# A four-layer kernel on one core: the first layer's end reordered and shared by two engines, last-layer biases moved out of VectorE's run loop

## The chip, the core and the metric

The kernel runs on 1 core of one Trainium2 chip. The metric is the device time of one execution in microseconds (us). All arithmetic is in 32-bit floats. The engines are named by what the profile calls them: PE is TensorE's matrix multiplication (PEld its weight load), DVE is VectorE, ACT is ScalarE, POOL is GpSimd and SP is SyncE, which only issues transfers here. A name with a q behind it (DVEq) is the engine's instruction queue.

## The reference

x has 32 batches of 32 rows of 128 numbers, so 1024 rows, which are 8 tiles of 128 rows. Four layers follow one another, each steered by a number per batch:

```python
# L0: down (128->32), gelu, the batch's own 32x32 expert, up, residual, layer norm
hidden = gelu(x @ down_W.T + down_b)
hidden = where(valid, hidden @ expert_W[i0].T + expert_b[i0], hidden) + domain_emb[i0]
x = layernorm(hidden @ up_W.T + up_b + x) * g0 + be0
# L1: one of 8 experts, 128 -> 512 -> 128, residual, layer norm
h = gelu(x @ Wi[i1] + bi[i1])
x = layernorm(h @ Wo[i1] + bo[i1] + x) * gamma[i1] + beta[i1]
# L2: one of three branches by i2 (two have two products, one has three), residual, layer norm
x = layernorm(x + branch(x, i2)) * g2 + be2
# L3: rotation of neighbouring pairs of numbers by theta and phi of the batch
```

## The kernel before, in words

Every engine has its own list of instructions, written out by hand, and waits for the others with semaphores (`wait_ge` and `then_inc`). Within an engine the order of the list is the order of execution. A helper `then` on VectorE and GpSimd lets the engine wait for its own last instruction.

**First layer.** x is transposed by TensorE (L444), copied from PSUM to `xT` by ScalarE (L656), in halves of 512 columns. GpSimd adds the up bias to give `xbT` (`add_up_bias`, L1106). TensorE multiplies `xbT` by a centring matrix (`center_x`, L481), which takes the mean off the residual, and adds the expert's output through a block-diagonal up matrix `up_diag` (L506, one product of 512 columns for each half of `hid2`). The experts are picked by one-hot rows (`pick`, 48 rows) times the table `ew` (48 rows), L451, and the biases by L495; the picked matrices stand block by block in `w_diag`, and `expert_project` (L486) uses them. VectorE adds the expert's bias (`add_bias`, L848). The eight tiles form two groups, `GROUPS_0 = ((0, 2, 4, 6), (1, 3, 5, 7))`. For each group ScalarE sums the squares (L685), GpSimd takes the root (`rstd_of`, L1133), VectorE scales group 0 to `z0` (L895) and ScalarE group 1 (L698), TensorE transposes (L526), and VectorE (L899) and ScalarE (L702) write the result with gain and offset to `x1T`. `keep_warm` (L437) are products of zeros that hold TensorE busy in waits.

**Sorting.** On VectorE the batches are sorted by their expert of the second layer. The result is 14 windows of 4 batches with one expert each (`win`: four columns of `x1T`, the expert and the place of the result). `cw`, `e_w`, `s_w` and `starts` (L855 to L865) give the windows' experts and starts, `rank` and `perm` (L872, L873) the order, and L520 the columns, which VectorE writes into `win` at L889.

**Run loop**, w from 0 to 13. GpSimd gathers the four batches of a window (`gather`, L1158), up to four windows ahead. TensorE does `up` (L539) of window w, `down` (L549 and L552) of window w-1 and the transpose back (`backT`, L560) of window w-3. ScalarE does the gelu (L712). VectorE's list for window w is `residual(w)` (L921), `norm_stats(w-1)` (L926, L927), `scatter(w-3)` (L941), in windows 5, 6 and 7 one step of `last_biases` (L907 or L909), the load of the next window's expert and place into registers (`window_block`, shown as TENSOR_LOAD at L315) and `normalize(w-1)` (L934). Between L927 and L934 GpSimd adds a constant (vpe, L1166) and takes the root (L1167).

**Behind the loop** come the branches of the third layer on all of x (L589 to L610), its layer norm, the rotation and the stores. `last_b`, the bias of each batch's branch, is read there by `add_last_bias` (L947).

SyncE issues all large loads in one list. It loads the windows' Wi (L389) when it has come to them and `win_ready` is set.

Of the kernel before, what the change touches and what calls it, by code (L numbers as in the profile page):

```python
# [27 lines left out]
i32 = mybir.dt.int32  # L28
# [5 lines left out]
P = 128  # L34
B, S, D = 32, 32, 128
NT = B * S // P
BT = P // S
# [15 lines left out]
L0_WAITS = (2, 4)  # L53
# [15 lines left out]
GROUPS_0 = ((0, 2, 4, 6), (1, 3, 5, 7))  # L69
# [4 lines left out]
L0_BANK = (4, 5)  # L74
Z0T_BANK = (0, 1)
# [11 lines left out]
def conditional_layers(nc, x, idx_domain, idx_expert, idx_cond, theta, phi,  # L87
# [5 lines left out]
    with ctx:  # L93
# [69 lines left out]
        win = sb("win", [1, NW * WROW], i32)  # L163
        order_i = sb("order_i", [1, B], i32)
# [22 lines left out]
        last_b = sb("last_b", [P, B])  # L187
        warm = sb("warm", [1, 4])
        mhalf = sb("mhalf", [P, NG])
        squares = sb("squares", [P, NT, D])  # L190
        sumsq = sb("sumsq", [P, NT])
        rstd = sb("rstd", [P, NT])
# [56 lines left out]
        xT_psum, xT_ready = sem("xT_psum"), sem("xT_ready")  # L249
# [7 lines left out]
        z0_ready = [sem(f"z0_ready{i}") for i in range(2)]  # L257
# [43 lines left out]
        def z0T(t):  # L301

            return group_tile(GROUPS_0, Z0T_BANK, t)

        def tile2(t):

            return group_tile(GROUPS_2, LAST_BANK, t)

# [17 lines left out]
        def window_block(engine, w):  # L326

            e, start = win_values(engine, w, BT, 2, TOK)
            return nc.s_assert_within(
                e, 0, E1 - 1, skip_runtime_bounds_check_because="clamped to the last expert on chip"), start  # L330
# [98 lines left out]
        def _(pe):  # L429
# [24 lines left out]
            def down_project(h):  # L454
                pe.wait_ge(xT_ready, h + 1)
# [22 lines left out]
            def center_x(h):  # L478
                pe.wait_ge(xb_ready, h + 1)
                for t in range(h * HALF, (h + 1) * HALF):  # L480
                    T.matmul(tile0(t), xbT[:, t * P:(t + 1) * P], center[:, :], start=(t < 2), stop=False,  # L481
                             skip_group_check=True)
# [6 lines left out]

            pe.wait_ge(center_ready, 1)  # L490
            pe.wait_ge(wgT_ready, 2)
            center_x(0)
            pe.wait_ge(ld_eb, 32)
            for n in range(2):
                last = T.matmul(bank[1][:, 0:A], picked[n], eb[:, n, :], start=(n == 0), stop=(n == 1))  # L495
# [4 lines left out]
            center_x(1)  # L500
            expert_project(1)

            pe.wait_ge(up_diag_ready, NG)
            for h in range(2):
                pe.wait_ge(hid2_ready, h + 1)
                T.matmul(bank[L0_BANK[h]][:, :], hid2[:, h * P:(h + 1) * P], up_diag.rearrange("p g d -> p (g d)"),  # L506
                         start=False, stop=True, skip_group_check=True).then_inc(o0_psum, 1)
# [730 lines left out]
```

## Time and profile before

| | us |
|---|---|
| median of 3 runs | 81.63 |
| lowest, highest | 81.4, 86.83 |
| the profiled execution | 81.63 |
| its span, first to last instruction | 79.9 |

| engine | busy us | share of the span |
|---|---|---|
| PE | 68.8 | 86% |
| PEld | 58.1 | 73% |
| DVE | 47.6 | 60% |
| ACT | 46.4 | 58% |
| POOL | 42.4 | 53% |

The first layer lasts until the first `up` product at 23.5 us, the run loop until about 58 us, and the rest is the third layer, the rotation and the stores. The chain that ended last is followed back from the last instruction, at each step to what released it or to the instruction ahead of it on its engine. A timeline row gives the start, the time, the instruction, its operands and shapes, and in brackets how long the engine was idle before it and what ended that.

### The profile page before, as it was taken

What the parts mean: (1) busy time and instruction counts of PE and PEld (TensorE: products, weight loads), DVE (VectorE), ACT (ScalarE), POOL (GpSimd) and SP (SyncE); (2) the same over time, 40 slices, a digit from 0 to 9 for tenths busy, and PEclk for the clock granted to TensorE, in tenths of its full rate; (3) what the DMA queues carried; (4) which work ended last, traced back from release to release, by engine and by line L of the source; (5) the groups of instructions that cost most, each with busy time, mean ns of one, the idle gap of its engine ahead of it and who ended that gap; (6) DMA issues with size and microseconds to landing.
All of it is one profiled execution on the core that took longest, in us unless ns stands there. A gap on an engine that the chain in (4) does not pass through costs nothing.

```text
span 79.9 us, 2091 instructions
## 1 busy us (share of the span) xinstructions
PE 68.8 (86%) x486; PEld 58.1 (73%) x486; DVE 47.6 (60%) x174; ACT 46.4 (58%) x155; POOL 42.4 (53%) x139
## 2 busy tenths in 40 slices
PE   4999999995769999999988999999999999994000
PEld 4955779754769999999878999887334889993000
DVE  4783813873531145666766665666799049697930
ACT  0332369795599555777664464553545488977500
POOL 5930386018537177666445666433384038588770
PEclk9999999999999999999999999999999999999965
DMA  0790699957821647363443321000000000011132
GB/s 1 162 184 12 162 325 289 277 135 221 285 60 23 169 149 148 123 147 132 124 122 131 140 77 54 12 0 0 0 0 0 0 8 0 0 30 53 33 81 66
DMA packets 7939, 7.86 MB, mean 98 GB/s; under 512 B 2006, under 2 KB 5048, under 8 KB 7928
## 3 DMA queue, kind: packets, MB, share of 16 engines
q1 hardware_dynamic: 7172, 7.38, 33.2%
q10 hardware_dynamic: 660, 0.16, 1.1%
q0 software_dynamic: 96, 0.20, 0.8%
q8 instruction: 4, 0.07, 0.3%
q14 instruction: 7, 0.06, 0.2%
HBM read 7.21 MB, written 0.52 MB: 97 GB/s over the span
## 4 chain that ended last, share of the span: by engine, by line
PE 61%; DVE 14%; POOL 8%; issue 7%; ACT 4%; POOLq 2%; DVEq 1%; ACTq 0%
PE bank L552 11%; PE bank L539 11%; PE bank L437 7%; PE bank L589 3%; PE bank L444 3%; PE bank L451 3%; PE bank L481 3%; POOL xs L1158 2%; PE bank L486 2%; PE bank L549 2%; PE bank L506 2%; DVE xrT L921 2%; DVE y_b L1017 2%; POOL rstd L1167 2%; DVE z L1006 2%
## 5 line engine op out<-in xcount | busy, mean ns | idle before, releaser
L712 ACT ACTIVATE hT<-bank,vecT 128x128 f32<-128x128 f32 x56 | 16.0, 367 | 10.9 <-PE bank L539 10.9
L539 PE MATMUL bank<-xs,wi_st 128*128 128x128 f32 x112 | 14.9, 277 | 0.6 <-POOL xs L1158 0.6
L552 PE MATMUL bank<-wo,hT 128*128 x112 | 15.0, 277 | 0.0
L539 PEld LDWEIGHTS bank<-xs,wi_st 128*128 128x128 f32 x112 | 13.6, 191 | 0.8 <-issue 0.8
L552 PEld LDWEIGHTS bank<-wo,hT 128*128 128x128 f32 x112 | 13.6, 192 | 0.0
L934 DVE TENSOR_SCALAR z<-bank,mv,rstd 128x128 f32<-128x128 f32 x14 | 5.7, 410 | 8.3 <-PE bank L560 5.2
L1133 POOL TENSOR_TENSOR rstd<-sumsq,mhalf 128x2 f32<-128x2 f32 (+2 forms) x7 | 5.3, 756 | 10.1 <-ACT squares L685 10.1
L1158 POOL COPY xs<-x1T 128x32 f32 x54 | 8.9, 211 | 2.9 <-ACT x1T L702 1.9
L744 ACT ACTIVATE h<-bank,vecT 128x512 f32<-128x512 f32 (+1 forms) x13 | 7.5, 588 | 4.9 <-PE bank L589 3.3
L1166 POOL TENSOR_SCALAR vpe<-mv 128x1 f32<-128x1 f32 x14 | 3.1, 221 | 13.1 <-DVE mv L927 13.1
L1167 POOL TENSOR_TENSOR rstd<-vpe,mhalf 128x1 f32<-128x1 f32 x14 | 7.9, 565 | 1.2
L437 PE MATMUL bank<-busy 128*128 128x128 f32 x42 | 7.4, 337 | 1.1 <-DVE busy L800 1.1
L589 PE MATMUL bank<-x2T,w 128*128 128x512 f32 (+1 forms) x20 | 7.8, 508 | 0.0
L437 PEld LDWEIGHTS bank<-busy 128*128 128x128 f32 x42 | 6.8, 246 | 1.1 <-DVE busy L800 1.1
L685 ACT ACTIVATE squares<-bank,root_eps 128x128 f32<-128x128 f32 x16 | 5.6, 368 | 2.4 <-PE bank L610 1.7
L941 DVE TENSOR_SCALAR x2T<-bank,vecT 128x128 f32 x14 | 5.7, 409 | 1.7 <-issue 0.2
L926 DVE BATCH_NORM_STATS2 st<-bank 128x6 f32<-128x128 f32 x14 | 4.1, 292 | 2.8 <-PE bank L552 2.8
L549 PE MATMUL bank<-ident,xrT 128*128 128x128 f32 x14 | 4.3, 305 | 0.7 <-DVE xrT L921 0.6
L589 PEld LDWEIGHTS bank<-x2T,w 128*128 128x128 f32 x20 | 3.5, 190 | 1.7 <-issue 1.0
L921 DVE TENSOR_SCALAR xrT<-xs,vecT 128x128 f32<-128x128 f32 x14 | 3.9, 280 | 1.1 <-POOL xs L1158 0.9
L755 ACT ACTIVATE y_a<-z,trig 128x64 f32<-128x64 f32 x14 | 3.9, 344 | 1.0 <-DVE z L1006 1.0
L1175 POOL TENSOR_TENSOR h<-h,holds 128x512 f32<-128x512 f32 (+1 forms) x4 | 3.9, 993 | 0.9 <-ACT h L744 0.6
(178 smaller groups left out, 130.7 us busy)
## 6 DMA issues: line engine op xcount, KB each, us to landing
wi_st<-in_L_cond_Wi SPq DMA_DIRECT2D x14, 256.0 KB, 2.9
x_tok<-in_x SPq DMA_DIRECT2D x2, 256.0 KB, 4.1
out_x<-y SPq DMA_DIRECT2D x15, 16.0 KB, 1.4
w<-in_L_cond_w_sr SPq DMA_DIRECT2D x1, 128.0 KB, 3.6
w2s<-in_L_cond_w_sr SPq DMA_DIRECT2D x1, 128.0 KB, 2.9
out_x<-y ACTq DMA_DIRECT2D x5, 16.0 KB, 1.7
ew<-in_L_cond_expert_W ACTq DMA_DIRECT2D x1, 64.0 KB, 3.2
up_rows<-in_L_cond_up_W SPq DMA_DIRECT2D x1, 64.0 KB, 4.0
```

What stands on the lines that cost most here:

```text
L437: T.matmul(bank[b][:, 0:P], busy[:, :], busy[:, :], start=True, stop=True)
L539: last = T.matmul(up_chunk(w, c), wi_st[:, w % 3, c * P:(c + 1) * P], xs[:, w % NXS, :], start=True, stop=True)
L549: T.matmul(o, xrT[:, w % 2, :], ident[:, :], start=True, stop=False, is_transpose=True)
L552: last = T.matmul(o, hT[:, w % 2, c * P:(c + 1) * P], wo[:, bass.ds(e, 1), c, :], start=False, stop=(c == NC1 - 1))
L589: T.matmul(bank[L2_BANK[h, k]][:, cols[0]:cols[1]], w1[:, k, :], x2T[:, h * HC + cols[0]:h * HC + cols[1]], start=True, stop=True).then_in ...
L685: last = V.activation(squares[:, t, :], tile(t), ACT.Square, scale=D ** -0.5, bias=root_eps[:, 0:1], accum_out=sumsq[:, t:t + 1])
L712: last = V.activation(hT[:, w % 2, c * P:(c + 1) * P], up_chunk(w, c), ACT.Gelu, bias=vecT[:, bass.ds(e * NC1 + (R_BI + c), 1)])
L744: V.activation(dst, bank[L2_BANK[h, k]][:, cols], ACT.Gelu, bias=vecT[:, r:r + 1]).then_inc(l2_gelu, 1)
L934: V.tensor_scalar(z1[:, w % LAG, :], bank[6 + w % 2][:, 0:D], mv1[:, w % 2, 0:1], rstd1[:, w % 2, 0:1], ALU.subtract, ALU.mult).then_inc(z ...
L941: V.tensor_scalar(x2T[:, bass.ds(c, P)], bank[w % 2][:, 0:P], vecT[:, bass.ds(e + R_G1, 1)], vecT[:, bass.ds(e + R_BE1, 1)], ALU.mult, ALU ...
L1158: last = V.tensor_copy(xs[:, w % NXS, j * S:(j + 1) * S], x1T[:, bass.ds(c, S)])
L1167: V.tensor_tensor(rstd1[:, w % 2, :], vpe1[:, w % 2, :], mhalf[:, 0:1], ALU.pow).then_inc(rstd1_ready, 1)
```

## The change

- ScalarE copies only the second half of `xT`; VectorE copies the first, between its two transposes of the picked weights. `xT_ready` becomes two semaphores.
- The first layer's groups become three: tiles 0, 2, 4, 6; tiles 5, 7; tiles 1, 3, with PSUM banks of their own. The second L506 product becomes two of 256 columns. TensorE's list is reordered: the first group is centred and finished, then the sorting products follow, then expert_project(1) with tiles 5 and 7, L520, the last two products, and `keep_warm(6)` comes behind them.
- ScalarE takes the squares of the first group and of tiles 1 and 3 and scales all six to `z0`; VectorE does tiles 5 and 7 with bn_stats and bn_aggr, and scales them. Both write two pairs of tiles of `x1T`. The constant of the norm is added by a step of its own (`vpe`) on GpSimd or VectorE. The second root covers four tiles.
- `up_diag` is built by GpSimd and no longer by ScalarE. The gelu table is loaded before the squares. GpSimd computes the angles ahead of `add_up_bias(1)`; `hold_r` and `spread` come behind the gathers of windows 0 and 1.
- VectorE's window sums stand ahead of the bias transposes, and experts and starts go into a second small tile `win_b`. In the run loop VectorE loads the two windows' registers at once, in odd windows (`window_blocks`), and before the loop those of windows 0 and 1, ahead of the first scaling.
- The steps of `last_biases` move to GpSimd's windows 4 to 8, as three products and two sums.
- `pick`, `ew` and the picks are written with the slice `[0:NE]`; NE is 48 before and after.

```diff
-GROUPS_0 = ((0, 2, 4, 6), (1, 3, 5, 7))
+GROUPS_0 = ((0, 2, 4, 6), (5, 7), (1, 3))
-L0_BANK = (4, 5)
-Z0T_BANK = (0, 1)
+L0_BANK = (4, 3, 5)
+Z0T_BANK = {0: 0, 4: 7, 5: 1, 1: 4}
...
+        def window_blocks(engine, w):
+            values = nc.values_load_multi_w_load_instructions(
+                win_b[0:1, 2 * w:2 * w + 4], engines=[engine], min_val=0, max_val=TOK,
...
@@ TensorE @@
-            center_x(0)
+            center_x(GROUPS_0[0])
...
             expert_project(0)
-            center_x(1)
-            expert_project(1)
-            pe.wait_ge(up_diag_ready, NG)
-            for h in range(2):
-                pe.wait_ge(hid2_ready, h + 1)
-                T.matmul(bank[L0_BANK[h]][:, :], hid2[:, h * P:(h + 1) * P], up_diag..., start=False, stop=True)
+            center_x(GROUPS_0[2])
             T.transpose(bank[6][:, 2 * P:2 * P + R_NR], vec_rows[:, :], ident[0:R_NR, 0:R_NR])
+            pe.wait_ge(up_diag_ready, 1)
+            pe.wait_ge(hid2_ready, 1)
+            T.matmul(bank[L0_BANK[0]][:, :], hid2[:, 0:P], up_all, start=False, stop=True).then_inc(o0_psum, 1)
...
-            keep_warm(6, 2)
+            expert_project(1)
+            center_x(GROUPS_0[1])
             pe.wait_ge(slot_ready, 1)
             T.matmul(bank[7][0:1, P:P + NW * BT], order_c[:, :], c_slot...).then_inc(cols_psum, 1)
+            pe.wait_ge(hid2_ready, 2)
+            for g, cols in ((1, slice(2 * D, 4 * D)), (2, slice(0, 2 * D))):
+                T.matmul(bank[L0_BANK[g]][:, 0:2 * D], hid2[:, P:2 * P], up_all[:, cols], ...).then_inc(o0_psum, 1)
+            keep_warm(6, 2)
+            pe.wait_ge(cols_ready, 1)
...
@@ ScalarE @@
+            squares_0(0)
             act.wait_ge(small_psum, 2)
             V.copy(sines_r[:, :], bank[6][0:B, 3 * P:3 * P + 8]).then_inc(sines_r_ready, 1)
             V.copy(vecT[:, 0:R_NR], bank[6][:, 2 * P:2 * P + R_NR]).then_inc(small_ready, 1)
+            squares_0(2)
+            scale_0(0, 1)
+            scale_0(2, 2)
...
+            for t, ready in ((0, 1), (1, 3)):
+                act.wait_ge(z0T_psum, ready)
+                dst, src = x1_pair(t)
+                last = V.activation(dst, src, ACT.Identity, bias=..., scale=...)
-            V.activation(warm[:, 2:3], warm[:, 3:4], ACT.Gelu)
...
@@ VectorE @@
+            transpose_weights(0)
+            dve.wait_ge(xT_psum, 1)
+            V.tensor_copy(xT[:, 0:HC], bank[0][:, :]).then_inc(xT_ready[0], 1)
+            transpose_weights(1)
...
+            dve.wait_ge(o0_psum, 2)
+            for n, t in enumerate(GROUPS_0[1]):
+                last = V.bn_stats(st0[:, n, :], tile0(t))
...
+            V.tensor_scalar(vpe[:, 5::2], mv0[:, :, 1], EPS02, None, ALU.add)
+            dve.wait_ge(sumsq_ready, L0_SUMS)
+            V.tensor_scalar(vpe[:, 1:5:2], sumsq[:, 1:5:2], 1.0 / D, EPS02, ALU.mult, ALU.add).then_inc(vpe_ready, 1)
+            cols = window_columns(ENG.DVE, 0, rest)
+            blocks = window_blocks(ENG.DVE, 0)
+            dve.wait_ge(rstd_ready, 2)
...
-                if 5 <= w < 8:
-                    last_biases(w - 5)
-                if w + 1 < NW:
-                    blocks.append(window_block(ENG.DVE, w + 1))
+                if w % 2 and w + 1 < NW:
+                    blocks += window_blocks(ENG.DVE, w + 1)
...
@@ GpSimd @@
             add_up_bias(0)
-            add_up_bias(1)
...
             last.then_inc(angles_ready, 1)
+            add_up_bias(1)
...
+            for g in range(NG):
+                then(V.tensor_scalar(up_diag[g * A:(g + 1) * A, g, :], upT[g * A:(g + 1) * A, :],
+                                     up_mean[g * A:(g + 1) * A, 0:1], 1.0, ALU.add, ALU.mult))
...
+            pool.wait_ge(sumsq_ready, 1)
+            then(V.tensor_scalar(vpe[:, 0::2], sumsq[:, 0::2], 1.0 / D, EPS02, ALU.mult, ALU.add))
+            V.tensor_tensor(rstd[:, 0::2], vpe[:, 0::2], mhalf[:, :], ALU.pow).then_inc(rstd_ready, 1)
+            pool.wait_ge(cols_ready, 1)
+            first = window_columns(ENG.Pool, 0, range(BT // 2))
+            pool.wait_ge(vpe_ready, 1)
+            V.tensor_tensor(rstd[:, 1::2], vpe[:, 1::2], mhalf[:, :], ALU.pow).then_inc(rstd_ready, 1)
...
                 if w + NXS < NW:
                     gather(w + NXS)
+                if 4 <= w < 7:
+                    c = w - 4
+                    then(V.tensor_scalar(bias_of[:, c, :], holds[:, c, :], vecT[:, R_LAST + c:R_LAST + c + 1], 1.0,
+                                         ALU.mult, ALU.mult))
+                if w == 7:
+                    then(V.tensor_tensor(last_b[:, :], bias_of[:, 0, :], bias_of[:, 1, :], ALU.add))
+                if w == 8:
+                    V.tensor_tensor(last_b[:, :], last_b[:, :], bias_of[:, 2, :], ALU.add).then_inc(last_b_ready, 1)
```

## Rows read from the trace of the kernel before

**Rows 1.** The page: TensorE clock granted, in 40 equal slices of the span

```profile
PEclk9999999999999999999999999999999999999965
```

**Rows 2.** Chain that ended last, first layer: start us, us, engine, tile, line

```profile
10.62 1.09 PE bank L481 x8
...
12.27 1.01 PE bank L486 x8
...
15.06 1.80 PE bank L506 x4
...
17.41 1.53 PE bank L437 x12
18.95 0.20 PE bank L520 x2
...
19.30 1.12 DVE z L895 x4
...
21.12 0.45 PE bank L437 x4
...
22.10 0.79 ACT x1T L702
...
23.52 2.14 PE bank L539 x16
```

**Rows 3.** Timeline of GpSimd, first layer: start us, us, instruction, shapes, idle before

```profile
7.87 0.69 POOL L1106 TENSOR_SCALAR xbT<-xT,up_col 128x512 f32<-128x512 f32 x1 [3.19 <-ACT xT L656]
...
10.60 0.17 POOL L1114 COPY ang<-bat 32x2 f32<-32x2 f32 x1
...
12.72 0.18 POOL L1125 CAST cond<-cond_i 32x1 f32<-32x1 int32 x1
...
19.08 1.02 POOL L1133 TENSOR_TENSOR rstd<-sumsq,mhalf 128x4 f32<-128x4 f32 x1 [0.27 <-ACT squares L685]
20.08 0.81 POOL L1141 TENSOR_SCALAR hold_r<-perm,hold_b 32x32 f32<-32x32 f32 x3
```

**Rows 4.** Timeline of ScalarE, first layer

```profile
11.93 1.67 ACT L672 ACTIVATE up_diag<-upT,up_mean 32x128 f32<-32x128 f32 x4
13.62 1.28 ACT L675 ACT_TABLE_LOAD   x1
...
16.10 0.37 ACT L685 ACTIVATE squares<-bank,root_eps 128x128 f32<-128x128 f32 x1 [0.70 <-PE bank L506]
...
17.48 0.38 ACT L685 ACTIVATE squares<-bank,root_eps 128x128 f32<-128x128 f32 x1
...
20.13 1.14 ACT L698 ACTIVATE z<-bank,rstd 128x128 f32<-128x128 f32 x4 [0.99 <-POOL rstd L1133]
```

**Rows 5.** Timeline of VectorE in the run loop

```profile
35.61 0.41 DVE L934 TENSOR_SCALAR z<-bank,mv,rstd 128x128 f32<-128x128 f32 x1 [0.51 <-PE bank L560]
...
37.11 0.23 DVE L907 TENSOR_SCALAR last_b<-holds,vecT 128x32 f32<-128x32 f32 x1
38.05 0.41 DVE L934 TENSOR_SCALAR z<-bank,mv,rstd 128x128 f32<-128x128 f32 x1 [0.72 <-PE bank L560]
...
45.07 0.41 DVE L934 TENSOR_SCALAR z<-bank,mv,rstd 128x128 f32<-128x128 f32 x1 [0.51 <-PE bank L560]
...
47.16 0.41 DVE L934 TENSOR_SCALAR z<-bank,mv,rstd 128x128 f32<-128x128 f32 x1 [0.51 <-PE bank L560]
```

**Rows 6.** Timeline of GpSimd in the run loop

```profile
36.73 0.22 POOL L1166 TENSOR_SCALAR vpe<-mv 128x1 f32<-128x1 f32 x1 [0.61 <-DVE mv L927]
...
37.55 0.65 POOL L1158 COPY xs<-x1T 128x32 f32 x4
```

**Rows 7.** Register loads of L315: ns min/median/max; VectorE from 37.3 to 46.7, then whole run

```profile
L315 DVEq TENSOR_LOAD <-win x5: 522/525/526, 37.4 to 46.3; - x5
...
L315 POOLq TENSOR_LOAD <-win x14: 316/319/725, 19.4 to 48.5; - x14
L315 PEldq TENSOR_LOAD <-win x14: 299/303/491, 21.4 to 50.9; - x14
```

More of the change, by code:

```diff
@@ L301, in z0T, with x1_pair @@
         def z0T(t):
-            return group_tile(GROUPS_0, Z0T_BANK, t)
+            first = [t, t - 2][t in (2, 6, 7, 3)]
+            return tiles(Z0T_BANK[first])[:, (t - first) // 2, :]
         def tile2(t):
             return group_tile(GROUPS_2, LAST_BANK, t)
+        def x1_pair(t):
+            view = x1T.rearrange("p (j h c) -> p j h c", h=2, c=P)
+            return view[:, t // 2:t // 2 + 2, t % 2, :], tiles(Z0T_BANK[t])[:, 0:2, :]
         def up_chunk(w, c):
@@ L324, in window_expert @@
             return win_values(engine, w, BT, 1, E1 - 1)[0]
[L326 to L330, printed above, removed]
+        def window_blocks(engine, w):
+            values = nc.values_load_multi_w_load_instructions(
+                win_b[0:1, 2 * w:2 * w + 4], engines=[engine], min_val=0, max_val=TOK,
+                skip_runtime_bounds_check_because="computed on chip, clamped to the last expert and to the junk columns")[1]
+            return [(nc.s_assert_within(values[2 * i], 0, E1 - 1,
+                                        skip_runtime_bounds_check_because="clamped to the last expert on chip"),
+                     values[2 * i + 1]) for i in range(2)]
         def tile_rows(engine, t, rows):
@@ L476, in _, with center_x @@
             down_project(1)
[L478 to L481, printed above, removed]
+            def center_x(tiles_of):
+                for t in tiles_of:
+                    pe.wait_ge(xb_ready, t // HALF + 1)
+                    T.matmul(tile0(t), xbT[:, t * P:(t + 1) * P], center[:, :], start=(t in (0, 1, 5)), stop=False,
                              skip_group_check=True)
@@ L747, in l2_squares @@
                 act.wait_ge(last_psum, g + 1)
-                sum_squares(GROUPS_2[g], tile2)
+                for t in GROUPS_2[g]:
+                    last = V.activation(squares[:, t, :], tile2(t), ACT.Square, scale=D ** -0.5,
+                                        bias=root_eps[:, 0:1], accum_out=sumsq[:, t:t + 1])
+                last.then_inc(sumsq_ready, 1)
             def l2_cosines(g):
@@ L1133, in rstd_of, with gather @@
                 V.tensor_tensor(rstd[:, ts], sumsq[:, ts], mhalf[:, 0:len(group)], ALU.pow).then_inc(rstd_ready, 1)
-            for g, group in enumerate(GROUPS_0):
-                rstd_of(g, group)
+            pool.wait_ge(sumsq_ready, 1)
[5 more added lines that the diff above has]
+            V.tensor_tensor(rstd[:, 1::2], vpe[:, 1::2], mhalf[:, :], ALU.pow).then_inc(rstd_ready, 1)
+            def gather(w):
+                own = range(BT // 2 if w == 0 else BT)
+                cols = first if w == 0 else window_columns(ENG.Pool, w, own)
+                if w == 0:
+                    pool.wait_ge(x1_ready, 2)
+                if w >= NXS:
+                    pool.wait_ge(up_done, 2 * (w - NXS + 1))
+                    pool.wait_ge(xr_ready, w - NXS + 1)
+                for j, c in zip(own, cols):
+                    last = V.tensor_copy(xs[:, w % NXS, j * S:(j + 1) * S], x1T[:, bass.ds(c, S)])
+                last.then_inc(xs_ready, 1)
+            gather(0)
+            gather(1)
             pool.wait_ge(perm_ready, 1)
```

174 lines of the change are left out of this document (84 added, 90 removed).

## The prediction, made before the change was measured

> **What bounds the kernel now.** I read the page first: the granted TensorE clock stands at its upper level in every slice but the last two, which lie behind the last matmul [rows 1]. So no stage in question is slow for the clock, and I went on to the chain that ended last, in order of time, and to the timelines of single engines. Two stretches matter.
>
> First layer. The chain is TensorE from 10.62 on (centring, picks of the biases, expert products, the two L506 products), then 12 idle matmuls of keep_warm at 17.41, then the column matmul L520 that VectorE waits for, then z (19.30), transposes, and x1T on ScalarE, which ends at 22.89; the first `up` matmul starts at 23.52, 0.63 later [rows 2]. A second path ends at the same place: squares on ScalarE, the second root on GpSimd (19.08 to 20.10) [rows 3], four z on ScalarE (20.13 to 21.27) [rows 4], four transposes, x1T. That second path is the one to beat.
>
> Run loop. The starts of VectorE's L934 show the pitch: 2.09 us from 45.07 to 47.16, but 2.44 from 35.61 to 38.05, and 9.46 for the four windows from 35.61 to 45.07 [rows 5]. Four windows at 2.09 are 8.36, so three windows lost 1.10 together. These are the windows with `last_biases`: its first product stands at 37.11 and ends at 37.34 [rows 5], the register load queued behind it starts at 37.4 and takes 0.53, to 37.93 [rows 7], and z starts 0.12 later. The root it needs was issued behind the vpe of 36.73 and is over when the gather starts, near 37.6 [rows 6]. So in these windows VectorE's own queue (product, wait, load) ends last, and in the others the circle of statistics, vpe, root and z does (0.97 from vpe to z where nothing else is in the way: 35.61 to 37.7 is again 2.09).
>
> **The change part by part.** The profiled execution took 81.63 us with a span of 79.9; 1.73 lies around it, and its time is also the median of the runs, so the sum is made against both.
>
> *Nothing changes in the picks.* `pick`, `ew` and `eb` have NE = 48 rows before and after; the slices [0:NE] name what was there. Zero.
>
> *xT's first half to VectorE.* 512 columns cost ScalarE 0.79 with two vector operands [rows 2] and GpSimd 0.69 [rows 3]; for VectorE I take the same and put xT[0] 0.15 later than before (bounds 0 and 0.3). VectorE waits for TensorE there anyway, and TensorE's down_project comes only just before 10.62, so the one reader that feels it is GpSimd's add_up_bias(0).
>
> *Angles ahead of add_up_bias(1).* The angle steps took 10.60 to 12.72, that is 2.12, and began as add_up_bias(1) ended. add_up_bias(0) stood at 7.87 with 0.69 [rows 3]; with the 0.15 it ends at 8.7, the angles at 10.8, add_up_bias(1) at 11.5, where both halves were there by 10.6 before. TensorE reaches tile 4 of the new first group at 10.62 + two of the four tiles of the 1.09 = 11.17 [rows 2] and stands until about 11.55, which is 0.38. Bounds: nothing if the chain is a third quicker, 0.7 if VectorE's copies to w_diag, which now run beside it, slow GpSimd.
>
> *up_diag to GpSimd.* Four products of 32x128. Between hold_r (0.27 each for 32 columns, 0.81 for three) and xbT (0.69 for 512) [rows 3] one costs 0.34, with the wait after each 0.42, so 1.7 from 11.55: ready at 13.3, and TensorE asks at about 14.4 (below). Even at 0.6 each with its wait it is hidden; cover 1.1. ScalarE loses the four of 1.67 [rows 4]; the Sin table loads at 11.93 instead of 13.62, the Gelu table (1.28, as the row shows) follows the sines and ends at about 15.1, before the squares can start. The Gelu load behind x1T disappears; it stood beside `up`, hence zero.
>
> *TensorE's order.* First group: 10.62 + six center tiles 1.63 + picks of the biases 0.56 (12.27 less 10.62 and 1.09) + expert_project(0) 1.01 + transposed vectors 0.2 (part of the 0.55 between 16.86 and 17.41) + half of 1.80 + the stall 0.38 = 15.3 for o0_psum 1, against 15.96 before. Then all the rest: the work between 10.62 and 17.41 is 6.79 and L520 is 0.20 [rows 2]; with the stall the last product ends at 10.62 + 6.79 + 0.20 + 0.38 = 18.0 (16.86 before). keep_warm follows (1.53), to 19.5.
>
> *ScalarE.* Four squares take 1.38 (16.10 to 17.48) [rows 4]: 15.4 to 16.8. Tiles 1 and 3 wait for the last product: 18.1 to 18.9. The first group is scaled at 18.95 to 20.1 (four z 1.14) [rows 4]; its root (a vpe of 0.22 as in [rows 6], a root of 1.02 as at 19.08) is ready at 18.4, no wait.
>
> *Second root.* The squares end at 18.9, vpe on VectorE 19.2, root of four columns 1.02 more [rows 3]: 20.3, against 20.10 before. VectorE's early loads of registers (two, at 0.53 or a little more each [rows 7]) run from 19.15 to 20.4 and just fit. Then z is shared: two tiles each, 0.57, to 21.0, where four took until 21.27. TensorE had the first group's transposes at 20.2 to 20.85, stands 0.45 in keep_warm [rows 2], and turns the last four tiles at 21.3 to 21.75 (0.45 between the keep_warm and x1T). x1T for two tiles costs about 0.57 (0.79 for four [rows 2], less 256 columns), so it ends at 22.4 instead of 22.89. **Front: 0.5 gained.** `up`(0) starts at 22.4 + 0.63 = 23.0.
>
> *GpSimd behind it.* hold_r and spread (0.81 + 0.29) move behind gather(1). `up`(1) starts when gather(1) is done, and both `up` end 2.14 after the first begins [rows 2], so `up`(1) alone (half of it, 1.07) covers hold_r's 0.81, and the transpose and the product that follow cover spread. Gathers 2 and 3 come 1.1 later relative to `up`, but a whole `down` and more stands ahead of their readers. Zero; without that cover up to 0.3.
>
> *Windows 5 to 7.* last_biases leaves VectorE: 3 x (2.46 - 2.09) = **1.1 gained**. On GpSimd one product of 128x32 with its wait, about 0.35 (0.27 as hold_r, 0.08 for the wait), stands behind the gather that ends at 38.2; the next vpe is then due at 36.73 + 2.09 = 38.82 [rows 6], so it is hidden with 0.25 to spare. If it took 0.7 the loss would be 0.1 per window.
>
> *Loads of four registers.* VectorE now loads two windows at once in every odd window. GpSimd's loads of four values take 0.32, TensorE's of one value 0.30 [rows 7]: the count does not show. So 0.53 stays 0.53. In a window without a product ahead it starts at 46.3 and ends at 46.8 [rows 7], with z at 47.16 [rows 5] and 0.12 between: 0.2 to spare. Upper bound: the length of two loads, 1.05, which is 0.3 late. I take zero. The Trainium skill, Runtime: NRT & Kernel Launch, Instruction fetch mechanics, prices a register load at about 0.2 us per register even in bulk; by that the four would cost 0.4 more than the two, 0.2 late per odd window, and over six such windows 1.2 of the gain would go. The rows of GpSimd and TensorE speak against it.
>
> *win_ready earlier.* The Wi loads are issued only once SyncE has sent its earlier ones, so they do not move.
>
> Sum: 79.9 - 0.5 - 1.1 = 78.3, and with the 1.73 around it **80.0 us**. The second and third layer behind the loop are the same and move with it.
>
> **Rivals.**
> - *Front gives nothing.* If the stall on xb is 0.7, or if the second root is 0.3 later because GpSimd's register load is in its way, x1T ends near 22.9: 79.9 - 1.1 + 1.73 = 80.5. For it: the second root comes later than before even in my sum. Against: only two tiles hang on it per engine.
> - *Loop gives nothing.* GpSimd is in the circle; if its new product with its wait takes about 1.0 instead of 0.35 (0.25 of spare and 0.37 to lose), or the root is held up, VectorE waits for the root instead: 79.9 - 0.5 + 1.73 = 81.1.
> - *The wide load counts.* Two loads' length, 0.3 late in six odd windows: 80.0 + 1.8 = 81.8; at a length between, about 80.9. What speaks against it are the equal loads of other engines; for it, that VectorE's own is longer than all of them. This is where the skill's rule above leads.
> - *Everything fits.* No stall on xb (0.4 more), and keep_warm not in the way of the last four tiles (0.3, from 21.3 to the 21.0 at which their z are done): 79.3. For it: both are small terms of my own sum that other work may swallow. Against: both stand in TensorE's list as it is written.
> - *Slower: the clock falls.* TensorE's waits move (11.2, 19.5 to 20.2, before `up`). If the granted clock fell to 1.2 GHz during one, the 2.0 us of work per window would be 4.0 at that level (an estimate: half the clock), so one window cancels the gain and two make it slower: 82.0 and up, 84 for two. Against: the longest wait before, 1.3 us in front of the transposes, left the clock at its upper level [rows 1], and every new one is shorter.
>
> **How the numbers follow.** The forecast, 80.0 (79.5 to 80.6), has 0.5; front nothing 0.18; loop nothing 0.10; wide load 0.09; everything fits 0.10; clock 0.03. The likeliest is 80.0. From 79.3 to 81.2 leaves about 2 in 10 outside. A measurement of this kernel tells 2% from no change, and 2% faster is at 80.0, right on the forecast: half of the forecast's 0.5 lies under it, all of "everything fits" and a little of the front's, together 0.42 for faster; the clock and some mishap of the wide load's upper bound give 0.04 for slower; 0.54 stays.
>
> **What would show it.** Right: L934's pitch is 2.1 in all windows from the third on; x1T ends at 22.3 to 22.6; a gap of about 0.4 before the third centred tile; no table load after 16. Wrong: VectorE's z waiting for the root in windows 5 to 7 at a pitch over 2.2; register loads on VectorE over 0.8 for four values; the second root ending after 20.7; up_diag being what the first large product waits for.

## The result, and the profile after

| | before | after |
|---|---|---|
| median of 12 executions, us | 81.63 | 84.76 |
| lowest, highest | 81.4, 86.91 | 80.77, 85.33 |
| the profiled execution | 81.63 | 81.10 |
| its span | 79.9 | 79.3 |
| after over before | | 0.9924 (0.9897 to 0.995) |

5 of the 12 executions of the kernel before and 10 of the 12 after took 82.9 us or more; the medians contain these, and the ratio, like every ratio below, leaves them out. By the ratio the change gains 0.76%, or 0.6 us, and the two profiled executions differ by 0.53. I had forecast 1.6.

The clock on the page of the kernel after, as in [rows 1]:

```profile
PEclk9999999999999999999999999999999999999995
```

No stage of it is slow for the clock. So the times of the two profiled executions can be laid beside each other, in three stretches, cut at the first `up` product and at the last z of the run loop:

| stretch | before | after | difference | forecast |
|---|---|---|---|---|
| to the first `up` | 23.52 | 24.06 | +0.54 | -0.5 |
| from there to the last z (L934, now L969) | 34.50 | 33.46 | -1.04 | -1.1 |
| the rest | 21.88 | 21.78 | -0.10 | 0 |

The loop gave what was forecast. The first layer gave a loss in place of a gain. First its chain, as in [rows 2], after:

```profile
12.23 0.71 PE bank L498 x4
...
15.24 1.05 PE bank L524 x2
...
16.65 1.01 PE bank L503 x8
...
18.37 1.07 PE bank L541 x4
...
19.47 0.63 ACT squares L702 x4
20.09 1.04 ACT z L708 x4
...
21.27 0.63 PE bank L549 x4
21.90 0.45 PE bank L454 x4
22.34 0.45 PE bank L549 x4
...
24.06 2.02 PE bank L562 x16
```

On TensorE's timeline the first of these rows shows the wait in front of the third centred tile:

```profile
12.23 0.71 PE L498 MATMUL bank<-center,xbT 128*128 128x128 f32 x4 [0.69 <-POOL xbT L1135]
```

Half of the +0.54 was there before any changed work could act. The transposes of x follow the first pick of the expert weights; on TensorE's timeline they begin here in the kernel before:

```profile
5.92 1.16 PE L444 MATMUL bank<-ident,x_tok 128*128 128x128 f32 x8
```

and here after:

```profile
6.20 1.16 PE L461 MATMUL bank<-ident,x_tok 128*128 128x128 f32 x8
```

That is 0.28 later, and the experiment that leaves the whole first layer as it was (e1 below) had its first `up` 0.30 later too (23.82), while one with the new first layer (e4) began these transposes at 5.91. From those transposes to the first `up` it takes 17.60 before, 17.59 in e1, f1 and g2 (below), which have the old order of the first layer, and 17.86 after. So the changed first layer costs 0.26 by itself, and where I set a time of after beside the forecast I take 0.28 off.

What came out otherwise stands in the other engines' timelines. GpSimd, as in [rows 3]:

```profile
8.26 0.69 POOL L1135 TENSOR_SCALAR xbT<-xT,up_col 128x512 f32<-128x512 f32 x1 [3.62 <-DVE xT L858]
...
9.73 0.35 POOL L1144 TENSOR_SCALAR turns<-turns 32x4 f32<-32x4 f32 x1
10.16 0.29 POOL L1146 TENSOR_SCALAR whole<-turns 32x4 f32<-32x4 f32 x1
...
11.12 0.27 POOL L1147 TENSOR_TENSOR ang<-ang,whole 32x4 f32<-32x4 f32 x1
11.48 0.69 POOL L1135 TENSOR_SCALAR xbT<-xT,up_col 128x512 f32<-128x512 f32 x1
12.38 1.75 POOL L1156 TENSOR_SCALAR up_diag<-upT,up_mean 32x128 f32<-32x128 f32 x4 [0.20 <-POOL xbT L1135]
...
20.37 1.02 POOL L1177 TENSOR_TENSOR rstd<-vpe,mhalf 128x4 f32<-128x4 f32 x1 [1.41 <-DVE vpe L929]
```

add_up_bias(0) at 8.26 (7.98 less the shift) is where I put it (8.0). The angle steps last from 8.91 to 11.48, 2.57 instead of 2.12. up_diag is ready at 14.2 and TensorE asks for it at 15.24, so it is hidden as forecast. VectorE's work beside the angles:

```profile
9.19 1.17 DVE L863 COPY w_diag<-wgT 32x256 f32<-32x256 f32 x3
...
11.65 0.56 DVE L875 TENSOR_SCALAR win<-e_w 1x14 int32<-1x14 f32 x1
```

The second of these is an operation on 14 numbers that takes 0.56, where its neighbours take 0.15 to 0.19; it ends as GpSimd's xbT (11.48 and 0.69) does. ScalarE, as in [rows 4]:

```profile
14.00 1.28 ACT L697 ACT_TABLE_LOAD   x1
...
16.33 0.28 ACT L702 ACTIVATE squares<-bank 128x128 f32<-128x128 f32 x1 [0.83 <-PE bank L524]
...
19.47 0.28 ACT L702 ACTIVATE squares<-bank 128x128 f32<-128x128 f32 x1 [1.85 <-PE bank L541]
```

The table load ends at 15.28, before the squares, as forecast. The squares of the first group now start 0.25 to 0.27 apart and take 0.28, against 0.37 in [rows 4].

The run loop on VectorE, as in [rows 5]. For windows 5 to 7 z is 2.15 or 2.16 apart (two rows of it), for window 8 2.20 (44.60 to 46.80), and in the first window after the moved steps 2.09 again (48.89):

```profile
38.13 0.41 DVE L969 TENSOR_SCALAR z<-bank,mv,rstd 128x128 f32<-128x128 f32 x1 [0.51 <-PE bank L583]
...
40.28 0.41 DVE L969 TENSOR_SCALAR z<-bank,mv,rstd 128x128 f32<-128x128 f32 x1 [0.57 <-POOL rstd L1206]
```

GpSimd beside it, as in [rows 6], and the statistics of VectorE that its vpe waits for:

```profile
38.63 0.28 POOL L1214 TENSOR_SCALAR bias_of<-holds,vecT 128x32 f32<-128x32 f32 x1
39.31 0.22 POOL L1205 TENSOR_SCALAR vpe<-mv 128x1 f32<-128x1 f32 x1 [0.40 <-DVE mv L962]
```

```profile
38.97 0.18 DVE L962 BATCH_NORM_AGGREGATE mv<-st 128x2 f32<-128x6 f32 x1
```

VectorE's register loads, now of four values, as in [rows 7]:

```profile
L342 DVEq TENSOR_LOAD <-win_b x7: 340/342/352, 21.0 to 50.2; - x7
```

VectorE's load of four values takes 342 ns where its load of two took 525 [rows 7]. I had taken 0.53 for it, and its rival 0.8 and more.

### The profile page after: what moved, and what is told of

The parts are those of the page before. It is cut to its first block, busy times and chain, and to the rows that moved or that the text cites. A ratio compares the mean times of both kernels' runs of the same rounds, so it can differ in the third digit from the quotient of the medians.

```text
span 79.3 us, 2102 instructions
## 1 busy us (share of the span) xinstructions
PE 69.4 (87%) x488; PEld 58.8 (74%) x488; DVE 49.3 (62%) x178; ACT 44.0 (55%) x149; POOL 45.6 (57%) x149
## 4 chain that ended last, share of the span: by engine, by line
PE 67%; DVE 9%; POOL 9%; issue 5%; ACT 5%; DVEq 1%; POOLq 0%
PE bank L562 16%; PE bank L575 15%; PE bank L454 5%; PE bank L612 3%; PE bank L572 3%; PE bank L503 3%; PE bank L498 2%; PE bank L583 2%; POOL xbT L1135 2%; PE bank L468 2%; DVE y_b L1046 2%; DVE z L1035 2%; PE bank L617 2%; PE bank L618 2%; POOL rstd L1206 1%
## 5 line engine op out<-in xcount | busy, mean ns | idle before, releaser
L969 DVE TENSOR_SCALAR z<-bank,mv,rstd 128x128 f32<-128x128 f32 x14 | 5.7, 410 | 8.6 <-POOL rstd L1206 6.5
L1169 POOL TENSOR_TENSOR rstd<-sumsq,mhalf 128x2 f32<-128x2 f32 (+1 forms) x5 | 3.2, 645 | 5.7 <-ACT squares L769 5.7
L1028 DVE TENSOR_TENSOR u<-bank,g2r 128x128 f32<-128x128 f32 x8 | 1.9, 285 | 3.9 <-ACT squares L769 3.0
```

The source lines that it names most:

```text
L969: V.tensor_scalar(z1[:, w % LAG, :], bank[6 + w % 2][:, 0:D], mv1[:, w % 2, 0:1], rstd1[:, w % 2, 0:1], ALU.subtract, ALU.mult).then_inc(z ...
```

## The experiments

The kernels of one group (e, f, g) ran on the same chip as the kernel before. The ratio is over the kernel before, as above. "Front" is from the start of x's transposes to the first `up`, "loop" from there to the last z, both from the profiled execution; a dash stands where matmuls of the first layer took about twice their time in that execution, so that its front can't be laid beside these. In the loop the granted clock stood at its upper level in all of them.

| run | ratio (interval) | front | loop |
|---|---|---|---|
| before | 1 | 17.60 | 34.50 |
| after | 0.9924 (0.9897 to 0.995) | 17.86 | 33.46 |
| e1_loop_only | 0.989 (0.9856 to 0.9925) | 17.59 | 33.41 |
| e2_front_only | 0.9937 (0.9886 to 0.9988) | - | 33.49 |
| e3_split_angles | 0.9861 (0.9811 to 0.9912) | - | 33.70 |
| e4_no_wdiag | one execution, 80.56 us | 17.66 | 33.44 |
| f1_loads_only | 0.99 (0.9853 to 0.9947) | 17.59 | 33.65 |
| f2_late_biases | none, lowest 81.12 us | - | 33.30 |
| f3_split_nowait | 0.9876 (0.9823 to 0.9929) | 17.27 | 33.73 |
| f4_two_value | one execution, 85.30 us | - | 33.51 |
| g1_nowait | not comparable, lowest 84.49 us | - | 33.09 |
| g2_old_front | 0.9829 (0.9783 to 0.9875) | 17.59 | 33.18 |
| g3_old_front_short | 0.9787 (0.9737 to 0.9837) | 17.21 | 33.18 |

### The loop by itself: e1, f1, e2, f4

**e1_loop_only** is the kernel before with the moved bias steps alone.

```diff
-                if 5 <= w < 8:
-                    last_biases(w - 5)
```

and, in GpSimd's list, the same products and sums in windows 4 to 8 as in the change.

> The kernel before with one part of the change alone: the last-layer biases leave VectorE's windows 5 to 7 and are made by GpSimd behind its gathers; first layer, tables, two-value register loads in every window stay as before. Theory (the loop gained 1.0, the first layer lost 0.5): 80.6 us, 1.0 less than before, L934's pitch in windows 5 to 7 at 2.1 to 2.2 instead of 2.44. Rival (part of the loop's gain is the register loads being halved): pitch stays over 2.25 there and the time is 81.0 or more.

Measured: ratio 0.989, span 79.0 against 79.9, front unchanged (17.59), loop 33.41. From the z at 38.01 to that at 46.63 the pitch is 2.15 or 2.16, and then it is 2.09. The loop part works alone, with no help from the loads.

**f1_loads_only** is the kernel before with VectorE's loads of four values in every odd window, and the biases left where they were.

```diff
-                if w + 1 < NW:
-                    blocks.append(window_block(ENG.DVE, w + 1))
+                if w % 2 and w + 1 < NW:
+                    blocks += window_blocks(ENG.DVE, w + 1)
```

> The kernel before with one part of the change alone: VectorE's registers for two windows are loaded at once from the small tile win_b in odd windows; the biases stay on VectorE in windows 5 to 7, first layer as before. Theory (the load behind the bias step, 0.53, was the larger half of what those windows lost, and the four-value load is only 0.34 and comes in every second window): pitches 2.2 to 2.3 instead of 2.45 in windows 5 to 7, 0.6 to 0.7 gained, 81.0 against 81.6. Rival (as in the prediction: the count of the loads changes nothing, only moving the biases does): 81.6, no change.

Measured: ratio 0.99, loop 33.65 (-0.85). In the three windows with bias steps z now looks like this:

```profile
35.48 0.41 DVE L939 TENSOR_SCALAR z<-bank,mv,rstd 128x128 f32<-128x128 f32 x1 [0.51 <-PE bank L564]
...
37.75 0.41 DVE L939 TENSOR_SCALAR z<-bank,mv,rstd 128x128 f32<-128x128 f32 x1 [0.54 <-PE bank L564]
...
39.95 0.41 DVE L939 TENSOR_SCALAR z<-bank,mv,rstd 128x128 f32<-128x128 f32 x1 [0.45 <-PE bank L564]
...
42.23 0.41 DVE L939 TENSOR_SCALAR z<-bank,mv,rstd 128x128 f32<-128x128 f32 x1 [0.54 <-PE bank L564]
```

2.27, 2.20 and 2.28, so 0.48 over three times 2.09, where the kernel before lost 1.10. More than half of the loss was the load behind the bias step, and the even window (2.20) has no load at all any more. The rest of its 0.85 is for the most part a late window of the kernel before (2.36, 49.25 to 51.61) that is 2.09 here. The prediction had priced this edit at zero.

**e2_front_only** is the reverse, the kernel after with the bias steps back on VectorE.

```diff
-                if w % 2 and w + 1 < NW:
+                if 5 <= w < 8:
+                    last_biases(w - 5)
+                if w % 2 and w + 1 < NW:
```

> The changed kernel with the last-layer biases put back on VectorE in windows 5 to 7. Theory (first layer lost 0.5): 82.1 us, slower than before by 0.5, x1T ends at 23.4, pitch in three windows 2.3 to 2.45. With the loads of four values at 0.34 instead of 0.53, the windows could lose 0.2 less each: then 81.6. Rival (the first layer is neutral, the 0.27 in front of the first pick was chance): 81.3 to 81.6 with x1T ending near 23.1.

Measured: ratio 0.9937 and lowest 81.19, where the expectation had 82.1, 81.6 with the cheap loads, and 81.3 to 81.6 in its rival. Its z in the three windows are 2.26, 2.20 and 2.28 apart (39.42, 41.68, 43.88, 46.16), about the 0.48 of f1, and its loop is 33.49. So the moved bias steps and the wide loads are not additive. The wide loads alone take 0.62 of the 1.10 away and the bias steps alone 0.97, and both together (33.46) no more than the bias steps alone (33.41).

The same four ratios price the first layer a second time: after against e1, which differ in it and in the loads, and e2 against f1, which differ in it alone, are both 0.3% to 0.4% longer, or 0.3 us. The intervals overlap, but it is what the front of 17.86 says (0.26).

**f4_two_value** asks whether it is the new tile or the count that makes the load cheap: the kernel after, with loads of two values out of `win_b` in every window.

```diff
-                win_b[0:1, 2 * w:2 * w + 4], engines=[engine], ...
+                win_b[0:1, 2 * w:2 * w + 2], engines=[engine], ...
```

> The changed kernel with loads of two values from win_b in every window instead of four in every second. It shows what VectorE's load of two values takes from that tile. By the count alone (0.2 per value): under 0.34. If two values cost more than four on this engine, as 0.53 before against 0.34 after suggests: 0.52. If the tile or its address made the difference: 0.34.

```profile
L342 DVEq TENSOR_LOAD <-win_b x14: 523/528/536, 24.9 to 56.4; - x14
```

From the same tile two values take 528 ns and four take 342. It is the count, and the smaller count is the dearer one. Its loop is 33.51 with these loads in every window and 33.46 without: once the bias steps are gone from VectorE, the dearer load costs next to nothing. Its time isn't used, as the first matmuls took twice their time in that execution (the first pick 2.07 us for 1.1).

### GpSimd's bias steps: f2, g1

In the kernel after, the windows behind a bias step on GpSimd have a pitch of 2.15 to 2.20. The step is over at 38.91 and the statistics are ready at 39.15, and yet vpe starts at 39.31, 0.16 behind them. Elsewhere it follows 0.10 behind (37.06 and 37.16). Two readings: the product disturbs VectorE through the memory port, or GpSimd's own list is late.

**f2_late_biases** moves the steps behind the last gathers, where GpSimd has a microsecond to spare.

```diff
-                if 4 <= w < 7:
-                    c = w - 4
-                    then(V.tensor_scalar(bias_of[:, c, :], ...))
+                if w == 10:
+                    for c in range(3):
+                        last = V.tensor_scalar(bias_of[:, c, :], ...)
+                    then(last)
```

(and the two sums in windows 11 and 12).

> The changed kernel with the bias products and sums on GpSimd in windows 10 to 12, where it has no gather, instead of 4 to 8. Theory (behind the gather each of them makes the next vpe 0.06 to 0.11 late): L934's pitch is 2.09 in all windows from the third on, 0.3 less than the changed kernel, 80.6 in like runs. Rival (the longer pitches 2.15 to 2.20 come from another cause in these windows, like the transfers): pitches unchanged, 80.9 or more.

Measured: lowest 81.12 against 80.77 of the kernel after, so its times show no gain. In its profile the pitch is 2.09 in windows 4 to 9, and 2.17 in the two windows behind a step with its wait (57.44, 59.61). The z of window 10 (55.27), still ahead of the steps, has a pitch of 2.20, but it has that in the kernel after too, where no step stands near it (51.09); that one has another cause, which stays open. GpSimd's vpe behind the first sum:

```profile
58.63 0.23 POOL L1205 TENSOR_SCALAR vpe<-mv 128x1 f32<-128x1 f32 x1 [1.08 <-DVE mv L962]
```

It had been idle for 1.08 before, so its own work was long done, and no product stands beside VectorE's statistics; still vpe starts 0.17 behind them (58.46 and 58.63). The delay goes where the steps go, and neither reading is quite it. What is left is the wait of `then` that stands between the step and the next wait in GpSimd's list. The last sum has none, and behind it vpe starts 0.10 behind the statistics (60.78 and 60.88).

**g1_nowait** takes just that wait away. The step still counts up its semaphore, and the next `then` (behind vpe) covers it.

```diff
-                    then(V.tensor_scalar(bias_of[:, c, :], ...))
+                    count(V.tensor_scalar(bias_of[:, c, :], ...))
```

> The changed kernel with the bias products and sums on GpSimd in the same windows, but without a wait of GpSimd's own behind each (the wait behind the next vpe covers them). Theory (a separate wait that ends the window makes the next vpe 0.07 late even when GpSimd is idle): vpe again 0.10 behind VectorE's statistics, pitches 2.09 instead of 2.15 to 2.20, about 0.3 less than the changed kernel, 80.6. Rival (GpSimd's extra 0.28 itself, or ports shared with VectorE, delays the circle): pitches stay at 2.15 or more.

Measured: 84.49 us at best. The granted clock was down for a part of the first layer (slices 8 to 12 of 40), so its time says nothing on the wait, and the expected 80.6 stays untested; the loop is 33.09, 0.37 less than the kernel after. GpSimd and VectorE there:

```profile
42.92 0.28 POOL L1219 TENSOR_SCALAR bias_of<-holds,vecT 128x32 f32<-128x32 f32 x1
43.53 0.22 POOL L1210 TENSOR_SCALAR vpe<-mv 128x1 f32<-128x1 f32 x1 [0.33 <-DVE mv L962]
```

```profile
42.42 0.41 DVE L969 TENSOR_SCALAR z<-bank,mv,rstd 128x128 f32<-128x128 f32 x1 [0.50 <-PE bank L583]
...
44.50 0.41 DVE L969 TENSOR_SCALAR z<-bank,mv,rstd 128x128 f32<-128x128 f32 x1 [0.50 <-PE bank L583]
```

The product is there (42.92, 0.28), GpSimd's idle time before vpe is 0.33, and z follows after 2.08. So one wait on the engine's own semaphore costs 0.06 to 0.07 in each of these windows, though the step that it waits for has been over for 0.2 when it would matter.

### The first layer: e3, e4, f3

**e3_split_angles** puts add_up_bias(1) between the fourth and the fifth angle step.

```diff
             then(V.tensor_scalar(turns[:, :], turns[:, :], ROUND, None, ALU.subtract))
+            add_up_bias(1)
             for n, part in enumerate((TWO_PI_HIGH, TWO_PI_LOW)):
```

(with the other add_up_bias(1) taken out).

> The changed kernel with GpSimd's add_up_bias(1) between the fourth and the fifth step of the angles instead of behind all of them. Theory (the first layer lost its gain in TensorE's wait for xb, 0.69 and a slow restart of 0.15): xb is whole at 11.1, no wait in front of the third centred tile, first large product ends 0.8 earlier at 15.5, and the time falls by 0.8 to 80.2. Rival (up_diag, which still comes after the angles, is what the product waits for next, or the end of the layer hangs on other waits): under 0.4 gained, 80.6 to 81.0.

Measured: 0.9861, lowest 80.57 against 80.77 of the kernel after. The intervals of the two overlap, so this is 0.2 to 0.5 us and no more than likely. It is less than TensorE's whole wait of 0.69 and nearer to the rival's 0.4 than to the theory's 0.8; f3 shows what comes next.

**e4_no_wdiag** cuts VectorE's three copies into `w_diag` to one number each.

```diff
-                last = V.tensor_copy(w_diag[g * A:(g + 1) * A, :, g * A:(g + 1) * A],
-                                     wgT[g * A:(g + 1) * A, :, 0:NK].rearrange("a o k -> a k o"))
+                last = V.tensor_copy(w_diag[g * A:(g + 1) * A, 0:1, g * A:g * A + 1],
+                                     wgT[g * A:(g + 1) * A, 0:1, 0:1].rearrange("a o k -> a k o"))
```

> The changed kernel with VectorE's three copies into w_diag cut to one number each (so the experts of three quarters of the batches are left out). It shows what the eight angle steps on GpSimd take without them beside. Theory (the copies and GpSimd's steps hold each other up): 2.1 from the first angle step to add_up_bias(1) instead of 2.57, xb whole 0.4 earlier. Rival (the chain is slower for another reason): 2.5 or more.

The last step of GpSimd's chain but one, and the xbT behind it:

```profile
10.30 0.32 POOL L1146 TENSOR_SCALAR whole<-turns 32x4 f32<-32x4 f32 x1
...
11.00 0.69 POOL L1135 TENSOR_SCALAR xbT<-xT,up_col 128x512 f32<-128x512 f32 x1
```

The chain lasts from 8.62 to 11.00, 2.38: between 2.12 and 2.57, and TensorE's wait is 0.49 and no longer 0.69. The 0.45 of the kernel after now splits. Its steps add up to 0.30 more than before the change; in e4 only the step at 10.30 is long (0.32 for 0.21), beside VectorE's L869, which has two operands in SBUF, and that is 0.11. So the copies into `w_diag` cost 0.19 by the difference of the two kernels, and VectorE's operations with two operands 0.11. In the kernel after itself the steps beside the copies are 0.22 longer than before and the one at 11.12, beside the operation L872 with two operands, 0.08. The other 0.15 is not in the steps: xbT starts 0.29 behind the start of the last step (10.71 and 11.00), where before the change a cast came next, 0.14 behind it.

The Trainium skill, SBUF — State Buffer, SBUF: two separate sides, says that VectorE in its two-port modes, or with two operands in SBUF, and GpSimd lock a shared pair of ports against each other for a whole instruction. The trace agrees where steps grow beside a copy and beside an operation on two SBUF tiles, though none is held up for the whole of a copy. VectorE's own L875 ends with the xbT that it stands beside: it takes 0.56 after, 0.55 in e2 and 0.37 in e4, and 0.17 to 0.20 in the kernel before (L861), f2, f3 and g1, where it stands clear of xbT. Not every operation is held up: before the change L839 (128x1) stands beside the second xbT and takes 0.15.

**f3_split_nowait** is e3 with `L0_WAITS = (0, 0, 6)`: the two idle products between the first group's transposes and those of the last four tiles move behind all of them.

```diff
-L0_WAITS = (2, 0, 4)
+L0_WAITS = (0, 0, 6)
```

> The angles split around add_up_bias(1) as before, and the keep_warm products between the first group's transposes and the last four tiles' moved behind them. Theory: the stall of 0.69 is gone and the last four transposes no longer wait 0.3 for idle products: 80.3 against 80.6 with the split alone. Rival (the last tiles wait for their root and z and not for TensorE): no difference to the split alone, 80.6; then the chain shows z before the last transposes.

Measured: ratio 0.9876, so by its times not faster than e3 (0.9861), as its rival had it. The two edits together give a front of 17.27, 0.59 less than the kernel after. The four tiles of the first center_x run without a break (10.70, 1.27). What ends last now, in the chain:

```profile
13.88 0.39 POOL up_diag L1156
...
14.31 0.11 POOL mhalf L1158
14.47 1.12 PE bank L524 x2
...
19.67 1.03 POOL rstd L1177
...
21.39 0.66 PE bank L549 x4
```

The first large product waits for GpSimd's up_diag and for the small memset (L1158) behind it that gives the signal; the prediction had up_diag hidden with 1.1 of cover. TensorE reaches the product at 14.2 and starts at 14.47. The stall on xb was part of that cover. Take it away, and the next late piece of the same engine takes 0.3 of the gain. The end of the chain has passed from ScalarE's list (19.47 and 20.09 after) to the second root and VectorE's z. The loop of this run has one window of 2.46 (43.88 to 46.34; 2.20 after), where GpSimd's vpe starts 0.47 behind the statistics (44.90 and 45.37). e3 has the same one, the kernels without the split don't. Its cause stays open; without it f3 would be 0.3 faster (an estimate: 2.46 less 2.20).

### A version out of what was learned: g2, g3

If the loop's part is good and the new order of the first layer is not, the old order with the small edits should beat the kernels before and after. **g2_old_front** is the kernel before with the wide loads, the bias steps on GpSimd in windows 10 to 12 without their own waits, and the squares without scale and offset (the constant is added by a vpe of its own).

```diff
-                    last = V.activation(squares[:, t, :], tile(t), ACT.Square, scale=D ** -0.5, ...
+                    last = V.activation(squares[:, t, :], tile0(t), ACT.Square, accum_out=sumsq[:, t:t + 1])
```

> The first layer in the order of before, but squares without scale and offset and the constant added by small steps of GpSimd and VectorE; the wide loads; the biases on GpSimd in windows 10 to 12 without own waits. keep_warm(6) stays. Theory: the squares end 0.7 earlier, so the second root ends 0.5 earlier, but the first z still waits for the columns behind keep_warm(6) and TensorE turns both groups one after the other, so x1T gains about 0.1; the loop gains 1.3: 80.2. Rival (the second root alone bounds the layer): x1T 0.5 earlier and 79.8.

Measured: 0.9829, front 17.59, loop 33.18 with every pitch from 31.68 on at 2.09 or 2.10, but the last (2.25, as in every kernel here). The cheaper squares gain nothing in the front: the chain runs through TensorE's keep_warm there, as in [rows 2].

```profile
17.67 1.53 PE bank L444 x12
```

**g3_old_front_short** shortens that one as well.

```diff
-            keep_warm(6, 2)
+            keep_warm(3, 2)
```

> As the kernel with the old order, with keep_warm(3) instead of (6) ahead of the column product. Theory (the columns behind keep_warm are the wait in front of the first z): first z 0.7 earlier, x1T 0.7 earlier, 79.5, 2.5% less than before. Rival (the root of the first group, or the second group, is next at once): under 0.3 less than with keep_warm(6).

Measured: 0.9787, lowest 79.54 against 80.06 of g2. Its chain:

```profile
16.03 1.15 ACT squares L700 x8
...
17.60 1.07 POOL rstd L1143
...
18.77 1.14 DVE z L907 x4
...
19.95 0.66 PE bank L533 x4
...
21.64 0.79 ACT x1T L711
```

The chain has left TensorE and runs through the squares, the first root, z and the transposes. The front is 17.21, 0.38 less than g2; I had expected 0.7. The first z starts 0.46 earlier, counted from the transposes of x, and no more, since the first group's root comes next, as the rival had it. By its ratio this kernel takes 2.1% less than the kernel before, and so less than the kernel after too, with the old order of the first layer. That doesn't show the old order to be the better one: the new order without its stall (f3) has a front of 17.27, and g3 is ahead of it by the loop (33.18 and 33.73).

## Why the prediction was wrong, step by step

The sign was right and the size not: 0.6 in place of 1.6. By its steps:

- **The angles ahead of add_up_bias(1), wrong.** I took 2.12 for the chain and a stall of 0.38; the chain took 2.57 and TensorE's wait ends 0.40 later than I had it (12.23 less 0.28 is 11.95, against 11.55). The bound of 0.7, for VectorE's copies beside it, was in the text, but I kept the chain at its old length. e4 shows what it is made of.
- **TensorE's sum to the first large product, too short.** Forecast 15.3, measured 16.29 less 0.28, or 16.01. The 0.71 are the 0.40 from above, 0.16 for starting anew (the two centred tiles behind the wait take 0.71, not 0.55) and 0.15 for the product (1.05, where I had half of 1.80).
- **TensorE's last product, 18.0 forecast, 19.16 measured.** Besides the 0.71 that it was already late, the second expert_project takes 1.01 and not 0.81 (it stands behind the small sorting products now, and stood behind center_x), and the product split in two takes 1.07 and not 0.90. Both durations came from rows with another predecessor in the list. Together 1.08 of the 1.16.
- **Squares, priced too dear.** 0.8 for two was 0.51, and 1.38 for four was 1.02. The Trainium skill, ScalarE: Activation LUTs, says each per-partition operand of an activation adds about 93 ns; here 0.37 became 0.28, which agrees. It gave back 0.3, so the second root ends 0.8 late, at 21.11 in place of 20.3.
- **The last transposes, 21.3 forecast, 22.06 measured,** behind keep_warm as the text had it, but keep_warm itself was late: the chain came from ScalarE's squares, its scaling of the first group (20.09) and the transposes (21.27). I had the first group scaled at 20.1 with room behind it; ScalarE's single list put the second squares ahead of it, 1.1 late.
- **Front in sum:** -0.5 forecast, +0.26 measured, and +0.28 in this execution that the change does not account for.
- **up_diag hidden, hold_r and spread hidden, the tables early, win_ready:** right. After 16 us there is no table load in the first layer, and behind the gather of window 0 TensorE does not wait for GpSimd's gathers. The first Wi loads are issued at 16.16 instead of 16.75, when SyncE's own list comes to them, and no `up` waits for them.
- **Windows 5 to 7 gain 1.1:** right in the sum, and partly for another reason. The loop gives 1.04; of it 1.10 in the three windows, but the bias steps on GpSimd, priced at nothing, cost 0.06, 0.07, 0.07 and 0.11 in the windows from 38.13 to 46.80 (their own wait: g1). What made up for it are a late window of 2.36 in the kernel before (49.25 to 51.61), which is 2.20 after, and 0.1 at the loop's start. So that 1.04 came so near to 1.1 is in part luck.
- **The wide load, zero:** wrong. The text said that the count does not show and used 0.53 for it. On VectorE it shows, downwards: 0.34. By itself (f1) this edit gains 0.85 in the loop. It did not change the sum only because the bias steps took away the same stall: with them gone from VectorE, two values or four make 0.05 in the loop (f4). The Trainium skill, Runtime: NRT & Kernel Launch, Instruction fetch mechanics, prices about 0.2 us per register; four values in 0.34, fewer ns than two in 0.53, do not follow it on VectorE.

Of the rivals, "front gives nothing" (80.5) came nearest: its first condition, a stall of 0.7, is the row at 12.23. The clock stood at its upper level in the profiled execution of the kernel after, so that rival plays no part in the stretches compared here. But it came true in others, and 0.03 was too little for it. In e2's profile, which has the first layer of the kernel after, TensorE waits as long in front of the third centred tile, and the clock is at its lower level from about 14.4 us on, for some 10 us; the first large product takes 2.08 instead of 1.12:

```profile
PEclk9999999555559999999999999999999999999965
```

```profile
11.64 0.71 PE L498 MATMUL bank<-center,xbT 128*128 128x128 f32 x4 [0.69 <-POOL xbT L1146]
...
14.66 2.08 PE L524 MATMUL bank<-up_diag,hid 128*128 128x512 f32 x2
```

The profiles of f2 and g1 show the same behind waits of 1.55 and 1.37. Going by the mean granted clock of each execution, it was under 0.95 in 6 of 12 executions of the kernel after and in 17 of all 44 of kernels with the new first layer, and never under 0.96 in the 58 that are on record with a clock for kernels with the old order. Whether it is the wait that does it stays open: the same 0.69 left the clock up in the profiled execution of the kernel after, and f3, without the wait, had it in 1 execution of 6.

## What to carry to other kernels

When an instruction chain is moved, its length goes with it only if its neighbours do: look up what will run beside it on the engine that shares its memory port, and treat the bound for contention as the value where the new neighbour is a copy or has two operands in SBUF. Sum a reordered list by rows that begin behind the same kind of predecessor, and add a restart (0.16 here) behind each wait. Before pricing two edits as two terms, ask whether both take away the same stall; here they gave 1.09 and 0.85 us alone, and 1.04 together. When an edit puts a wait into TensorE's list, look at the granted clock of every execution, and not only of the profiled one.

## What the runs showed of the hardware that I had not expected

- On VectorE a load of two registers took 525 ns (528 from another tile) and one of four 342 ns. On GpSimd four took 319, on TensorE one took 303 [rows 7].
- A wait on the engine's own semaphore, long satisfied, cost 0.06 to 0.07 us per window in front of the next wait (f2, g1).
- An operation on 14 numbers took 0.56 us and ended with another engine's 0.69 us operation that stood beside it; away from that one it took 0.17 to 0.20.
- In 17 of 44 executions with the new first layer the mean granted clock of TensorE was under 0.95, in none of 58 with the old; the cause stays open.
